# Graph attention on eight cores: r in PSUM, the sums of x on GpSimd, another order of chunks and of x pieces

## The edit

Seven things change together:

- r moves from SBUF to two banks of PSUM. The query scores are written there in four quarters in place of two halves, the exponential works in place, and the limit on r (now 2^96, as high as the mask) is applied to the second half before its first use and to the first half after its first use.
- The seven additions of x and the three folds go from VectorE to GpSimd, which waits only for the x pieces.
- The accumulators get 3 and 3 banks in place of 4 and 3 and a spare one. The last chunk lies in both sets: its first half of tiles in one and its second half in the other.
- The chunks are 8, 8, 12, 20, 16.
- The first x piece is issued from ScalarE's queue, the others from SyncE's as before.
- Pieces 2 and 3 of x are issued before adjacency blocks 4 and 5 in place of 1 and 2; later pieces also move back by one to four blocks, and chunk 3 has five pieces.
- The scoring schedule, the lag of the merges (4 blocks in place of 6) and the order of the last two units follow.

```diff
-CHUNKS = [T, 8, 12, 16, 20]
+CHUNKS = [T, 8, 12, 20, 16]
...
-X_PIECES = [(0, 0, 4, -1), (0, 4, 8, -1), (1, 0, 4, 1), (1, 4, 8, 2)]
-X_PIECES += [(2, 4 * k, 4 * k + 4, (6, 8, 9)[k]) for k in range(3)]
-X_PIECES += [(3, 4 * k, 4 * k + 4, 14 + 2 * k) for k in range(4)]
-X_PIECES += [(4, 4 * k, 4 * k + 4, (30, 32, 34, 36, 37)[k]) for k in range(5)]
+X_PIECES = [(0, 0, 4, -1), (0, 4, 8, -1), (1, 0, 4, 4), (1, 4, 8, 5)]
+X_PIECES += [(2, 4 * k, 4 * k + 4, (8, 10, 11)[k]) for k in range(3)]
+X_PIECES += [(3, 4 * k, 4 * k + 4, (15, 17, 18, 20, 21)[k]) for k in range(5)]
+X_PIECES += [(4, 4 * k, 4 * k + 4, (34, 36, 38, 40)[k]) for k in range(4)]
 DOT_SLOTS = 4
-MERGE_LAG = 6
+MERGE_LAG = 4
...
-LAST_TILES = (4, 5, 7, 6)
-UNITS = [(0, 2), (2, 4), (4, 6), (7, 8), (6, 7)]
+LAST_TILES = (4, 5, 6, 7)
+UNITS = [(0, 2), (2, 4), (4, 6), (6, 7), (7, 8)]
+LAST_PLACE = [(0, 0), (0, 1), (1, 0), (1, 1), (0, 0), (0, 1), (1, 0), (2, 0)]
-WARM = (5, 4, 4)
+WARM = (5, 2, 4)
-LIMIT = 2.0 ** 95
+LIMIT = OPEN
...
-SCORE_AFTER = {2: [2], 4: [3], 8: [4], 10: [5], 11: [6], 16: [7], 18: [8], 20: [9], 22: [10],
-               32: [11], 34: [12], 36: [13], 38: [14], 39: [15]}
-ARGS_AFTER = {6: 1, 14: 2, 25: 3, 42: 4}
-SUM_AFTER = {12: 1, 24: 2, 27: 3, 29: 4, 40: 5, 43: 6, 45: 7}
-X_FOLD_AFTER = 47
-X_MEAN_AFTER = 49
-BASE_AFTER = 52
+SCORE_AFTER = {4: [2], 5: [3], 8: [4], 10: [5], 11: [6], 16: [7], 18: [8], 19: [9], 21: [10], 22: [11],
+               36: [12], 38: [13], 40: [14], 42: [15]}
+ARGS_AFTER = {6: 1, 14: 2, 25: 3, 45: 4}
+X_MEAN_AFTER = 50
+BASE_AFTER = 53
-SPREAD_AFTER = {4: 1, 11: 2, 22: 3, 39: 4}
+SPREAD_AFTER = {5: 1, 12: 2, 23: 3, 43: 4}
...
-        r = sb("r", [P, NQ])
+        r_ps = ctx.enter_context(nc.psum_tensor("r_ps", [P, 2, HQ], F32))
+        r = r_ps[:, :, :].rearrange("p h q -> p (h q)")
...
         @block.gpsimd
+            for k in range(1, NB // T):
+                for piece in (0, 1) if k == 1 else ():
+                    pool.wait_ge(s_x[piece], 16)
+                for piece in (2 * k, 2 * k + 1):
+                    pool.wait_ge(s_x[piece], 16)
+                if k >= 2:
+                    pool.wait_ge(s_xa, k - 1)
+                nc.gpsimd.tensor_tensor(x_acc[:, :, :], x_all[:, 0:T, :] if k == 1 else x_acc[:, :, :],
+                                        x_all[:, k * T:k * T + T, :], ALU.add).then_inc(s_xa, 1)
+            pool.wait_ge(s_xa, NB // T - 1)
+            after(nc.gpsimd.tensor_tensor(x_acc[:, 0:4, :], x_acc[:, 0:4, :], x_acc[:, 4:8, :], ALU.add))
+            after(nc.gpsimd.tensor_tensor(x_acc[:, 0:2, :], x_acc[:, 0:2, :], x_acc[:, 2:4, :], ALU.add))
+            nc.gpsimd.tensor_tensor(x_sum[:, :], x_acc[:, 0, :], x_acc[:, 1, :], ALU.add).then_inc(s_xs, 1)
...
         @block.scalar
+            act.dma_start(x_all[:, 0:X_PIECES[0][2], :], x[0, :, :, :]).then_inc(s_x[0], 16)
...
-                nc.scalar.activation(r[:, q], sq_ps[half], ACT.Exp, scale=SLOPE, bias=g_bias[:, :]).then_inc(s_re, 1)
+                nc.scalar.activation(r[:, q], r[:, q], ACT.Exp, scale=SLOPE, bias=g_bias[:, :]).then_inc(s_re, 1)
...
-            after(nc.vector.tensor_scalar(mask[:, 0, 0:HQ], adj[:, 0, 0:HQ], OPEN, 0.0, ALU.mult, ALU.max))
-            for half in range(2):
+            after(nc.vector.tensor_scalar(mask[:, 0, 0:HQ], adj[:, 0, 0:HQ], 0.0, OPEN, ALU.is_gt, ALU.mult))
+            def limit_r(half):
                 q = slice(half * HQ, half * HQ + HQ)
-                dve.wait_ge(s_re, half + 1)
                 nc.vector.tensor_scalar(r[:, q], r[:, q], LIMIT, None, ALU.min).then_inc(s_r, 1)
-                dve.wait_ge(s_r, half + 1)
-                dve.wait_ge(s_bu, 1)
-                half_weights(0, half)
+            dve.wait_ge(s_re, 1)
+            dve.wait_ge(s_bu, 1)
+            half_weights(0, 0)
+            dve.wait_ge(s_re, 2)
+            limit_r(1)
+            dve.wait_ge(s_r, 1)
+            half_weights(0, 1)
+            dve.wait_ge(s_wts_half, 1)
+            limit_r(0)
+            dve.wait_ge(s_r, 2)
...
@@ TensorE @@
-            def query_scores(half):
+            def query_scores(quarter):
+                half, at = quarter // 2, quarter % 2 * (HQ // 2)
...
             query_scores(0)
             spread(0)
             query_scores(1)
+            query_scores(2)
+            query_scores(3)
...
-                    if c == 1:
-                        pe.wait_ge(s_re, 2)
...
-                if n == 0:
-                    pe.wait_ge(s_merge, NC - 1)
...
+                if i == FULL:
+                    pe.wait_ge(s_merge, NC - 2)
+                if i == FULL + PAIRS:
+                    pe.wait_ge(s_merge, NC - 1)
```

More of the change, by code:

```diff
@@ L18 @@
 NC = len(CHUNKS)
-X_PIECES = [(0, 0, 4, -1), (0, 4, 8, -1), (1, 0, 4, 1), (1, 4, 8, 2)]
-X_PIECES += [(2, 4 * k, 4 * k + 4, (6, 8, 9)[k]) for k in range(3)]
-X_PIECES += [(3, 4 * k, 4 * k + 4, 14 + 2 * k) for k in range(4)]
-X_PIECES += [(4, 4 * k, 4 * k + 4, (30, 32, 34, 36, 37)[k]) for k in range(5)]
-X_COUNT = [sum(piece[0] <= c for piece in X_PIECES) for c in range(NC)]
+X_PIECES = [(0, 0, 4, -1), (0, 4, 8, -1), (1, 0, 4, 4), (1, 4, 8, 5)]
+X_PIECES += [(2, 4 * k, 4 * k + 4, (8, 10, 11)[k]) for k in range(3)]
+X_PIECES += [(3, 4 * k, 4 * k + 4, (15, 17, 18, 20, 21)[k]) for k in range(5)]
+X_PIECES += [(4, 4 * k, 4 * k + 4, (34, 36, 38, 40)[k]) for k in range(4)]
 DOT_SLOTS = 4
-MERGE_LAG = 6
+MERGE_LAG = 4
 ADJ_SLOTS = 12
@@ L37 @@
 BY_TILE = 4
-LAST_TILES = (4, 5, 7, 6)
-BANKS = [(0, 2), (2, 4), (4, 7), (7, 8)]
-UNITS = [(0, 2), (2, 4), (4, 6), (7, 8), (6, 7)]
+LAST_TILES = (4, 5, 6, 7)
+UNITS = [(0, 2), (2, 4), (4, 6), (6, 7), (7, 8)]
+LAST_PLACE = [(0, 0), (0, 1), (1, 0), (1, 1), (0, 0), (0, 1), (1, 0), (2, 0)]
 NU = len(UNITS)
-WARM = (5, 4, 4)
+WARM = (5, 2, 4)
 SLOPE = 0.8
@@ L143, in build @@
         shift = sb("shift", [P, T])
-        acc_a = ctx.enter_context(nc.psum_tensor("acc_a", [P, 4, 512], F32))
+        acc_a = ctx.enter_context(nc.psum_tensor("acc_a", [P, 3, 512], F32))
         acc_b = ctx.enter_context(nc.psum_tensor("acc_b", [P, 3, 512], F32))
[L149 to L161, removed]
+        r_ps = ctx.enter_context(nc.psum_tensor("r_ps", [P, 2, HQ], F32))
+        r = r_ps[:, :, :].rearrange("p h q -> p (h q)")
+        acc_set = [acc_a if (NC - 1 - c) % 2 == 0 else acc_b for c in range(NC)]
+        k_key_ps = acc_a[:, 0, 0:D]
+        k_qry_ps = acc_a[:, 1, 0:P]
+        warm_ps = acc_a[:, 2, 0:P]
+        xt_ps = [acc_b[:, half, :] for half in range(2)]
+        spread_ps = [acc_b[:, 2, 0:P]] + [acc_set[c][:, 2, 0:P] for c in range(1, NC)]
+        x_mean_ps = acc_a[:, 2, 0:D]
+        st_ps = [bank[:, 0:2 * P].rearrange("p (t d) -> p t d", d=P) for bank in (acc_a[:, 2, :], r_ps[:, 0, :])]
+        h_ps = [acc_a[:, i, 0:2 * D].rearrange("p (t d) -> p t d", d=D) for i in range(2)]
         def place(c, t):
-            if in_a[c]:
-                return next((n, t - lo) for n, (lo, hi) in enumerate(BANKS) if lo <= t < hi)
-            return t // 3, t % 3
+            if c < NC - 1:
+                return acc_set[c], t // 3, t % 3
+            return (acc_a, acc_b)[t // (T // 2)], *LAST_PLACE[t]
         def acc(c, t):
-            bank, k = place(c, t)
-            return (acc_a if in_a[c] else acc_b)[:, bank, k * E:(k + 1) * E]
+            at, bank, k = place(c, t)
+            return at[:, bank, k * E:(k + 1) * E]
         def chunk_of(i):
@@ L179, in parts_of @@
             six = flat[:, 0:6 * E].rearrange("p (k n) -> p k n", k=2)
[L180 to L184, removed]
+            return [(six, acc_set[c][:, 0:2, 0:3 * E]), (flat[:, 6 * E:8 * E], acc_set[c][:, 2, 0:2 * E])]
         s_wa = sem("wT_and_a_loaded")
@@ L247, in load_x @@
                 sp.dma_start(x_all[:, START[c] + lo:START[c] + hi, :], x[k, :, :, :]).then_inc(s_x[k], 16)
-            load_x(0)
             load_x(1)
@@ L323, in _ @@
                 q = slice(half * HQ, half * HQ + HQ)
-                act.wait_ge(s_sq, half + 1)
+                act.wait_ge(s_sq, 2 * half + 2)
                 act.wait_ge(s_g, 1)
-                nc.scalar.activation(r[:, q], sq_ps[half], ACT.Exp, scale=SLOPE, bias=g_bias[:, :]).then_inc(s_re, 1)
+                nc.scalar.activation(r[:, q], r[:, q], ACT.Exp, scale=SLOPE, bias=g_bias[:, :]).then_inc(s_re, 1)
                 if half == 0:
@@ L430, in exponents @@
                 dve.wait_ge(s_spread, c + 1)
-                after(nc.vector.reduce_max(kmax[:, c:c + 1], spread_ps, AX.X))
+                after(nc.vector.reduce_max(kmax[:, c:c + 1], spread_ps[c], AX.X))
                 if c == 0:
@@ L470, in merge @@
                 last.then_inc(s_merge, 1)
[L472 to L476, removed]
             score(0)
@@ L509, in _ @@
                     merge(MERGE_AFTER[i])
[L510 to L516, removed]
                 if i == BASE_AFTER:
@@ L535, in sums @@
                 dve.wait_ge(s_acc, n + 1)
-                bank, k = place(NC - 1, lo)
```

(17 more changed lines are left out.)

## What the kernel has to compute

```python
def reference(x, adj, W, a):              # x 8192x128 f32, adj 8192x8192 int32
    Wh = x @ W                            # W 128x128
    a1, a2 = a[:128], a[128:]
    s_key, s_qry = Wh @ a1, Wh @ a2
    e = leaky_relu(s_qry[:, None] + s_key[None, :], negative_slope=0.2)
    scores = where(adj > 0, e, -1e9)
    attention = softmax(scores, axis=1)
    return layernorm(x + elu(attention @ Wh), axis=-1)
```

## The kernel as it stood

| what | value |
|---|---|
| time, median of 2 runs | 148.8 us (148.34 to 149.26) |
| the profiled execution's own time | 148.18 us |
| its span on the slowest core | 146.4 us (cores: 145.3 to 146.4) |
| TensorE busy (PE) | 132.1 us, 90% |
| VectorE busy (DVE) | 125.4 us, 86% |
| ScalarE busy (ACT) | 100.0 us, 68% |
| GpSimd busy (POOL) | 0.9 us, 1% |
| moved | 38.61 MB, mean 264 GB/s |
| mean granted TensorE clock | 0.978 to 0.993 |

### Profiler output for the unedited kernel

The page is one execution under the profiler, slowest core; times in us unless marked ns, Lnnn a source line. Parts: engine busy times, 40 slices in busy tenths (PEclk is TensorE's granted clock), DMA queues, the critical chain, the costliest instruction groups (busy, mean ns, idle before and its releaser), DMA issues.

```text
span 146.3 us, 3072 instructions; the slowest of 8 cores (145.3 to 146.4 us)
## 1 busy us (share of the span) xinstructions
PE 132.1 (90%) x1102; PEld 127.8 (87%) x1102; DVE 125.4 (86%) x305; ACT 100.0 (68%) x179; POOL 0.9 (1%) x9
## 2 busy tenths in 40 slices
PE   7986799999999998999999999999999999996630
PEld 7956699989899997999999998999999999995510
DVE  0539698789998899999999999999999999964572
ACT  3156868689776678787755967798999874124552
POOL 2000000000000000000000000000000000000000
PEclk9999999999999999999999999999999999999965
DMA  7799999999999999999999999999999960000112
GB/s 99 188 302 324 365 309 334 353 333 340 333 311 305 309 325 338 338 340 319 340 346 344 273 297 345 324 327 360 348 325 348 338 225 2 0 0 0 40 36 72
DMA packets 12543, 38.61 MB, mean 264 GB/s; under 512 B 1392, under 2 KB 2288, under 8 KB 12528
## 3 DMA queue, kind: packets, MB, share of 16 engines
q1 hardware_dynamic: 12528, 38.41, 80.5%
HBM read 37.88 MB, written 0.52 MB: 263 GB/s over the span
## 4 chain that ended last, share of the span: by engine, by line
PE 48%; DMA 24%; DVE 11%; SPq 8%; issue 5%; ACT 3%; DVEq 0%
PE acc_a L658 30%; DMA adj<-adjT 24%; PE acc_b L658 15%; SPq L261 5%; DVE wts L443 3%; SPq L247 3%; DVE dot L421 2%; ACT mask L302 1%; PE acc_b L731 1%; PE acc_b L721 1%; DVE x_all L552 1%; DVE x_acc L475 1%; DVE z_all L468 1%; DVE stats L576 1%; DVE x_all L561 1%
## 5 line engine op out<-in xcount | busy, mean ns | idle before, releaser
L302 ACT ACTIVATE mask<-adj 128x1024 bf16<-128x1024 int32 (+1 forms) x65 | 67.0, 1034 | 20.8 <-DMA adj<-adjT 19.7
L658 PE MATMUL acc_a<-z_all,wts 128*128 128x129 f32 x640 | 74.8, 276 | 3.3 <-DVE wts L443 3.2
L658 PEld LDWEIGHTS acc_a<-z_all,wts 128*128 128x128 f32 x640 | 72.8, 192 | 4.6 <-issue 3.4
L443 DVE SCALAR_TENSOR_TENSOR wts<-r,u,mask 128x1024 f32<-128x1024 f32 (+1 forms) x50 | 60.8, 1239 | 4.6 <-ACT mask L302 4.1
L658 PE MATMUL acc_b<-z_all,wts 128*128 128x129 f32 x384 | 44.5, 276 | 0.9 <-DVE wts L443 0.8
L658 PEld LDWEIGHTS acc_b<-z_all,wts 128*128 128x128 f32 x384 | 43.5, 192 | 1.6 <-issue 1.0
L319 ACT ACTIVATE z_all<-x_all,z_all 128x128 f32<-128x128 f32 x64 | 24.2, 390 | 0.0
L451 DVE SCALAR_TENSOR_TENSOR wts<-r,u,mask 128x512 f32<-128x512 f32 x32 | 21.5, 746 | 0.0
L421 DVE SCALAR_TENSOR_TENSOR dot<-x_all,k_key 128x128 f32<-128x128 f32 x64 | 14.8, 289 | 1.2 <-DMA x_all<-x 1.1
L475 DVE TENSOR_TENSOR x_acc<-x_acc,x_all 128x1024 f32<-128x1024 f32 x6 | 7.3, 1220 | 0.0
L644 PE MATMUL acc_a<-ones 128*128 128x128 f32 x26 | 5.5, 382 | 1.1 <-DVE ones L410 1.1
(11 more groups left out here) (62 smaller groups left out, 54.4 us busy)
## 6 DMA issues: line engine op xcount, KB each, us to landing
adj<-adjT SPq DMA_DIRECT2D x64, 512.0 KB, 17.2
x_all<-x SPq DMA_DIRECT2D x16, 256.0 KB, 15.9
out<-x_all SPq DMA_DIRECT2D x3, 128.0 KB, 1.9
out<-x_all SPq DMA_DIRECT2D x2, 64.0 KB, 1.7
wa_t<-WTa SPq DMA_DIRECT2D x1, 65.0 KB, 1.9
w_in<-W SPq DMA_DIRECT2D x1, 64.0 KB, 16.1
```

Source lines behind the costliest of these rows:

```text
L302: return nc.scalar.activation(mask[:, i % MASK_SLOTS, lo:hi], adj[:, i % ADJ_SLOTS, lo:hi], ACT.Relu, scale=OPEN)
L443: return nc.vector.scalar_tensor_tensor(out=wts[:, i % W_SLOTS, lo:hi], in0=r[:, lo:hi], scalar=u[:, i:i + 1], in1=mask[:, i % MASK_SLOTS, ...
L658: return nc.tensor.matmul(acc(c, t), lhs, z_all[:, j, :], start=j == START[c] and place(c, t)[1] == 0, stop=j == END[c] - 1, skip_group_ch ...
```

## Forecast, written ahead of the run

The prediction took TensorE to set the end, movable only by its start and its waits before about 58 us. 148.8 - 0.6 = 148.2 us, likeliest 148.0 us for a little more start kept; 8 in 10 between 146.2 and 149.6 us.

## On the chip

The edit cost 1.8% of the run time.

| | before | after |
|---|---|---|
| time, median | 148.54 us (10 runs) | 151.38 us (11 runs) |
| ratio, 95% interval | | 1.0177 (1.0146 to 1.0207) |
| profiled execution's own time | 148.18 us | 150.30 us |
| its span on the slowest core | 146.4 us | 148.4 us |
| VectorE's scores of x, mean of 64 | 290 ns | 402 ns |

The changed kernel is slower by 1.8%. The forecast was 148.0 us, a small gain, and the time lies above its range (146.2 to 149.6 us). All ratios compare undisturbed executions: in some, whatever the kernel, the cores of one die run at a lower granted clock and take a few per cent longer.

What follows compares the result with a forecast made beforehand.

Steps and rivals of the forecast that it cites:

- The way to the other side that the prediction named: Before block 23: GpSimd's first four or five additions each hold VectorE's scoring up 0.5 us, 2 to 2.5 us, giving 150.5 us.
- Block 23 on TensorE 0.6 us earlier: Around 58 us: the gain left from the earlier start and the moved merge, 0.6 us, the only term in the sum.
- The merge, which was to fall into idle time: Before block 23: the first merge (1.41 us), which delayed block 22's weights, is done after block 19 in idle time.
- The start gains 0.8 us: At the start: r's limit (0.43 us) leaves the first weights' path, first x pieces issue about 0.4 us sooner; 0.8 us taken.
- the early stage swallows a head start: Up to block 20: VectorE still waits for that block's mask at 49.95 us, so the early gain is mostly taken back.
- VectorE time taken out behind 58 us buys nothing: From 58 to 128 us: TensorE is busy 69.45 of 70 us, so moving most additions and folds off VectorE gains nothing.
- the weights cost the same per element with r in PSUM: VectorE's weights: reading r from PSUM should cost the same per element.
- the tail is unchanged: End of the kernel: the tail, ruled by TensorE's order of tiles, stays unchanged.

## Afterwards

### Why the prediction was wrong

The main cause of the slowdown: GpSimd's additions, each 2.37 us long, start when their x pieces have landed, which is when VectorE scores x, and a VectorE score waits for the end of the addition that it falls into. Single scores grew from 0.28 us to 1.30, 1.67, 2.44 and 1.33 us before key block 23, 5.6 us in all on the slowest core (3.7 to 6.7 us on the eight), and TensorE came to wait for VectorE. With the same additions held until the scores were done, the kernel went from a ratio of 1.0177 to the kernel before (1.0146 to 1.0207) to 0.9931 (0.9896 to 0.9967); with the additions back on VectorE it stood at 1.0009 (0.9988 to 1.0031). The Trainium skill, page "SBUF — State Buffer", section "SBUF: two separate sides", says that a VectorE instruction with two SBUF inputs and a GpSimd instruction that reads SBUF share a port pair as an exclusive lock, and that the later one fully blocks. The traces agree: the scores, with both tensors in SBUF, end 0.15 us after the addition, and the weights, with r in PSUM, take 1.22 us each while an addition runs. That both engines read x isn't needed for it: a score also waited out a fold of GpSimd's own sums, 1.35 us beside 1.42 us.

Point by point:

- **The way to the other side that the prediction named was the right one; it was left out of the sum and sized too small.** It was just this, GpSimd reading x while VectorE scores it, and the sum put it at nothing, with no reason. Its price was 0.5 us for each of four or five additions, which no row gave, 2 to 2.5 us in all; that made 150.5 us, beyond the top of the stated range. Four of the five early additions caught a score, and they held VectorE for 1.0 to 2.2 us each, 5.6 us. A stop for a whole instruction must be priced by the length of the other engine's instruction. No row of the profile before had a GpSimd addition; VectorE's took 1.22 us, and GpSimd's turned out to take 2.37 us, 1.95 times as long. The Trainium skill, page "GPSIMD Engine Reference", section "Elementwise — side-by-side cycle accounting", gives 1.96 at 2,048 elements in a row; the trace agrees, with 1.95 at 1,024.
- **"Block 23 on TensorE 0.6 us earlier" failed.** Block 23 started 3.05 us later (61.16 us against 58.11, medians of the cores). On the slowest core VectorE was busy for all of the time from 42 to 54 us, and TensorE waited 1.3 to 3.2 us for block 20. With the additions held until the scores were done, block 23 started at 58.12 us: even without the standing still, the expected 0.6 us weren't there. The merge, which was to fall into idle time, now stood with the scores in front of block 20's weights, and TensorE waited 1.28 to 1.35 us for them, in place of the half microsecond for block 22 before.
- **The granted clock wasn't in the sum.** On three of eight cores it fell from full speed to half, right after the wait for block 20, and 64 records took 8.82 to 9.02 us in place of 7.53, up to 1.5 us more. The slowest core is one of the three. But a core that kept its clock and stood still for 5.9 us ended only 0.1 us sooner, so the fall isn't needed for most of the loss.
- **"The start gains 0.8 us" didn't come in the measured profile, and no run shows that it mattered.** With the first x piece on a queue of its own, the small load of weights that everything waits for arrived later: its first matmul started at 3.99 to 5.09 us in place of 3.35, and the first product at 12.0 us (median) in place of 11.3. With that piece alone put back on SyncE's queue, the first product came at 10.5 us, but the ratio was 1.0123 (1.0083 to 1.0164), overlapping the change's own. The start with two queues isn't settled by one profile: with the additions held, and still two queues, the median was 10.5 us as well, and single cores lay between 10.2 and 12.6 us. That the early stage swallows a head start was foreseen, and held.
- **"VectorE time taken out behind 58 us buys nothing" was wrong.** The step read TensorE's 69.45 of 70 us busy as full speed. With the additions off VectorE, TensorE made 16 records more in the same 60 us on one core (539 in place of 523), 1.8 us, both in the changed kernel and with the additions held, and 520 when they were put back on VectorE. Over the eight cores the medians are 528 before, 540 changed, 536 held and 525 put back. This softened the loss: 3.05 us at block 23 had shrunk to 1.9 us at the first transposes.
- **Held:** the weights cost the same per element with r in PSUM (1,275 ns against 1,281), and the tail is unchanged, about 21.5 us from the first transposes to the end in both kernels.

### What to carry to other kernels

Before work moves from VectorE to GpSimd, look at which VectorE instructions will run beside it: in these traces those with two SBUF tensors stood still until GpSimd's addition of SBUF tensors ended, and those with one of the tensors in PSUM didn't. Make GpSimd wait until such instructions are over if its result has time, as one wait here turned a loss of 1.8% into a gain of 0.7%. And a busy share of 99% on TensorE needn't be the full rate: count its records in two equal stretches.

### What the runs showed of the hardware that wasn't expected

- Busy time hides small waits: 60 us on one core held 523 records with TensorE busy for 59.48 us, and 539 records at 60.00 us, both at full clock. That is 1.84 against 1.78 us per block of 16 records. The start times of the records show where it goes: before, 13 of them came later than the usual 0.11 us after the one in front, by 1.85 us in all, of which 0.52 us shows as idle time. A record lasts 0.28 us, so a shorter wait stays hidden under the one in front of it. Six of the 13 came 0.15 us after the end of a VectorE instruction that made weights, and six right behind these. In the changed kernel no core has such a late start in this stretch.
- The fall of the granted clock doesn't follow from the length of one wait. In the changed kernel it fell on cores that had waited 2.06, 2.41 and 2.64 us, and held on cores that had waited 1.98, 2.39, 2.67 and 3.23 us. With the first x piece back on SyncE's queue it also fell at 32 us on two cores, after waits of 1.97 and 2.00 us.
- An additional queue at the start isn't free: the 65 KB of weights, issued at 0.74 us in both kernels, let their first matmul start at 3.35 us on every core with one queue and at 3.99 to 5.09 us with two. With the additions held, and with them back on VectorE, also with two queues, it started at 3.35 to 4.73 us and at 3.71 to 5.00 us, so the cost varies from run to run and from core to core.
